# Arranging only the first job's head pairs on TensorE, and staging the other pairs of keys, key difference and first queries through DRAM

## What was changed

Only head pairs 0 and 1, those of job 0, are arranged on TensorE: 4 arrangements of 2 banks in attention (and the 2 that precede it, as before) instead of 16 with 44 banks. All six sources (queries 3, keys 3, 2, 1 and 0, gap) are written with their six products to DRAM (768 KB each) and read back into head pairs 2 to 7 (576 KB each), by SyncE's queue, in a fixed order before that queue's other work of layer 0. Job 0's units wait for the arrangements, units of later jobs for the staging of what they read. The ones are loaded in two pieces, head pairs 2 to 7 at the start and 0 and 1 after the last arrangement. ScalarE's first exponential waits until all six writes have landed. The planner's estimates of arrivals change, and with them the order of events it finds.

```diff
--- before.py
+++ after.py
@@ -95,13 +95,13 @@
         place += count
 
 
-def stage_spread_parts(sp, rows_of, parts_dram, chunk, staged):
+def stage_spread_parts(sp, home, parts_dram, first, staged):
 
     spread = parts_dram.rearrange("(l h b d) r t -> h b (d r) l t", h=2, b=2, d=D)
-    for side in range(2):
+    for side, begin in ((0, first), (1, 0)):
         for half in range(2):
-            home = rows_of(half, slice(64 * half, 64 * half + SCORE_ROWS), chunk)
-            sp.dma_start(home[:, 4 * side:4 * side + 4], spread[side, half]).then_inc(staged, 16)
+            rows = home[64 * half:64 * half + SCORE_ROWS]
+            sp.dma_start(rows[:, 4 * side + begin:4 * side + 4], spread[side, half][:, begin:]).then_inc(staged, 16)
 
 
 def stage_parts(sp, rows_of, parts_dram, chunk, staged):
@@ -111,8 +111,8 @@
         sp.dma_start(rows_of(half, slice(64 * half, 64 * half + SCORE_ROWS), chunk), by_half[half]).then_inc(staged, 16)
 
 
-def layer0_front(core, ps, c, x_chunks, first_weights, others, weights, qs, ks, rows_of, wqkv, bias, bias_v, bout, w_fc,
-                 w_proj, fbT, v, x, xn, cols, tern, m1, values, parts, places, tables, q_parts_dram, q_staged, gap):
+def layer0_front(core, ps, c, x_chunks, first_weights, others, weights, qs, ks, ones, wqkv, bias, bias_v, bout, w_fc,
+                 w_proj, fbT, v, x, xn, cols, tern, m1, values, parts, places, tables, q_parts_dram, q_staged, early_dram, early_staged, gap):
 
 
 
@@ -151,6 +151,8 @@
     arranged, taken, late_chain, late_split = (
         core.sem(f"p0_{n}") for n in ("arranged", "taken", "late_chain", "late_split"))
     stored = [core.sem(f"p0_stored{m}") for m in range(U - LATE)]
+    written = [core.sem(f"p0_written{e}") for e in range(len(EARLY))]
+    ones_there = core.sem("l0_ones_there")
     w = [w_fc[:], w_proj[:].rearrange("p (g d) -> p g d", g=G)]
     FIRST, WEIGHTS, OTHERS = 16 * len(first_weights), 16 * len(weights), 16 * len(others)
 
@@ -176,6 +178,29 @@
             sp.dma_start(dst, src).then_inc(w_landed, 16)
         for dst, src in others:
             sp.dma_start(dst, src).then_inc(landed, 16)
+        for half in range(2):
+            row = 64 * half + SCORE_ROWS
+            sp.dma_start(ks[row:row + SHIFT_ROWS, 2:], ones[:, 2:]).then_inc(ones_there, 16)
+
+        def write(e):
+            key = EARLY[e]
+            if key == "gap":
+                sp.wait_ge(gap_split, 1)
+                write_parts(sp, early_dram[e], gap_parts, K_RUNS, written[e])
+            else:
+                u = PROJECTED.index(key)
+                sp.wait_ge(split, u + 1)
+                write_parts(sp, early_dram[e], parts[:, u], K_RUNS if key[0] else Q_RUNS, written[e])
+
+        def stage(e):
+            key = EARLY[e]
+            home = gap["keys"] if key == "gap" else ks[:, :, columns_of(key[1])] if key[0] else qs[:, key[1]]
+            sp.wait_ge(written[e], STORED)
+            stage_spread_parts(sp, home, early_dram[e], 2, early_staged[e])
+
+        for task, e in TRANSFERS_EARLY:
+            (write if task == "write" else stage)(e)
+        sp.wait_ge(ones_there, 32)
 
     def scalar(act):
         x_load(act, 1)
@@ -283,7 +308,7 @@
         sp.wait_ge(late_split, m + 1)
         write_parts(sp, q_parts_dram[:, :, columns_of(n)], late_parts[:, m % 2], Q_RUNS, stored[m])
         sp.wait_ge(stored[m], STORED)
-        stage_spread_parts(sp, rows_of[0], q_parts_dram[:, :, columns_of(n)], n, q_staged[n])
+        stage_spread_parts(sp, qs[:, n], q_parts_dram[:, :, columns_of(n)], 0, q_staged[n])
 
     def late_splits(pool, m):
 
@@ -491,7 +516,7 @@
         before = [SIDES[m][0:2] for m in range(n) if SIDES[m][2]]
         return freed(*before[-1]) if SIDES[n][2] and before else None
 
-    return programs, tern_made, biased, (sides, side_bank, arrange, late_splits, late_transfers)
+    return programs, tern_made, biased, (sides, side_bank, arrange, late_splits, late_transfers), [(sem, STORED) for sem in written]
 
 
 BANKS, RING = 7, 4
@@ -504,7 +529,7 @@
     ACT_OP, ACT_COLUMN, ACT_TAIL = 50, 1 / 1.2, 120
     DVE_OP, DVE_COLUMN, DVE_TAIL = 64, 1 / 0.96, 90
     MAXIMA, LOADED, CLEAR, SQUARE, RECIPROCAL = 900, 2400, 700, 1500, 250
-    ONES, COLD = 3000, 1.0
+    ONES, COLD = 3000, 1.3
     WHOLE = {"turn": (60, P), "norm": (220, P), "flip": (900, CH), "proj": (900, CH), "fc": (900, CH), "lora": (900, CH), "pr": (900, CH),
              "sums": (3800, P), "applied": (500, P), "turned": (120, OWN), "output": (450, OWN)}
 
@@ -620,11 +645,11 @@
         if key[0] == "q" and key[1] != ORDER[0]:
             return self.arrives[key]
         if n:
-            return state.homes[-1] if len(state.homes) == len(self.homes) else NEVER
+            return self.arrives[key]
         for place, (home, pairs) in enumerate(self.homes):
             if home == key and pairs[0] == 0:
                 return state.homes[place] if place < len(state.homes) else NEVER
-        return self.arrives[key]
+        return 0
 
     def operands(self, state, n, unit):
         if not self.homes:
@@ -913,10 +938,12 @@
 
 
 FIRST_PAIRS, SECOND_PAIRS, OTHER_PAIRS = (0, 1), (2, 3), (4, 5, 6, 7)
-ARRANGED = (((1, 2), FIRST_PAIRS), ((0, 3), OTHER_PAIRS), ((1, 1), FIRST_PAIRS), ((0, 3), SECOND_PAIRS), ((1, 3), OTHER_PAIRS),
-            ("gap", FIRST_PAIRS), ((1, 3), SECOND_PAIRS), ((1, 0), FIRST_PAIRS), ((1, 2), OTHER_PAIRS), ((1, 2), SECOND_PAIRS),
-            ((1, 1), OTHER_PAIRS), ((1, 1), SECOND_PAIRS), ("gap", OTHER_PAIRS), ("gap", SECOND_PAIRS), ((1, 0), OTHER_PAIRS),
-            ((1, 0), SECOND_PAIRS))
+ARRANGED = tuple((key, (0, 1)) for key in ((1, 2), (1, 1), "gap", (1, 0)))
+
+
+EARLY = ((0, 3), (1, 3), (1, 2), (1, 1), "gap", (1, 0))
+TRANSFERS_EARLY = (("write", 0), ("write", 1), ("write", 2), ("stage", 0), ("stage", 1), ("write", 3), ("stage", 2), ("write", 5), ("write", 4),
+                   ("stage", 3), ("stage", 5), ("stage", 4))
 M1_SEEN = 15
 TRANSFERS, LAST_SPLIT = (60, 74, 92), 80
 HOMES = tuple((key if key == "gap" else ("qk"[key[0]], key[1]), pairs) for key, pairs in ARRANGED)
@@ -961,7 +988,7 @@
 EVERY = Plan(CH, ORDER,
              every_unit,
              [[(t, max(0, t - TC * cq) * P, P if t >= TC * cq else 0) for t in range(TC * (cq + 1))] for cq in range(NC)],
-             {("q", 3): 0, ("k", 3): 0, ("k", 2): 0, ("q", 2): 60000, ("q", 1): 70000, ("q", 0): 80000, "fc": 28000, "pr": 36000},
+             {("q", 3): 20000, ("k", 3): 25000, ("k", 2): 30000, ("k", 1): 40000, ("k", 0): 45000, "gap": 45000, ("q", 2): 60000, ("q", 1): 70000, ("q", 0): 80000, "fc": 28000, "pr": 36000},
              network=[unit for n in ORDER
                       for unit in (*[("up", n, g) for g in range(F0 // P)], *[("down", n, i) for i in range(TC)])], search=(SEARCH, 700, 1.0), homes=HOMES, sides=SIDES)
 
@@ -992,7 +1019,7 @@
 
 
 def attention(nc, core, ps, tag, plan, c, qs, ks, values, masks, wo, base, out, q_staged, k_staged, probs,
-              more_loads=None, loads_after=None, before=None, base_ready=None, network=None, others=None, aside=None, roots=None, gap=None, sides=None, ones=None, ctx_cols=None):
+              more_loads=None, loads_after=None, before=None, base_ready=None, network=None, others=None, aside=None, roots=None, gap=None, sides=None, ones=None, ctx_cols=None, parts_written=(), early_staged=None):
 
 
 
@@ -1050,7 +1077,7 @@
 
         if plan.homes and (key[0] != "q" or key[1] == ORDER[0]):
             if n:
-                return exped, plan.at["arrange", last_keys, len(HOMES[-1][1]) - 1] + 1
+                return early_staged[EARLY.index(key if key == "gap" else ("qk".index(key[0]), key[1]))], 2 * STAGED
             steps = [e for e, (home, pairs) in enumerate(plan.homes) if home == key and pairs[0] == 0]
             return (exped, plan.at["arrange", steps[0], 1] + 1) if steps else None
         return {"q": q_staged, "k": k_staged}[key[0]][key[1]]
@@ -1097,7 +1124,7 @@
                     sp.wait_ge(exped, plan.at["arrange", e, len(HOMES[e][1]) - 1] + 1)
                     for half in range(2):
                         row = 64 * half + SCORE_ROWS
-                        sp.dma_start(ks[row:row + SHIFT_ROWS], ones).then_inc(ones_placed, 16)
+                        sp.dma_start(ks[row:row + SHIFT_ROWS, 0:2], ones[:, 0:2]).then_inc(ones_placed, 16)
                 if kind == "unit" and units[e][0] == "turn":
 
                     n = units[e][1]
@@ -1291,6 +1318,9 @@
                 before["scalar"](act)
             for kind, e in events:
                 if kind == "scores":
+                    if e == 0 and sides:
+                        for sem, value in parts_written:
+                            act.wait_ge(sem, value)
                     k, s = e // SB, e % SB
                     skip = groups[k][1][1]
                     half, prs = heads_of(s)
@@ -2124,6 +2154,8 @@
         q_parts_dram = core.dram("q_parts", (P, PRODUCTS, OWN), BF16)
```

(12 more changed lines are left out.)

## The computation

```python
x = L0_attn_x
xn = _layernorm(x)
# attention of layer 0, H, D = 16, 8, on every core
qkv = (xn @ Wqkv + bqkv).reshape(B, S, 3, H, D)
q, k, v = qkv[:, :, 0], qkv[:, :, 1], qkv[:, :, 2]
scores = einsum('bthd,bshd->bhts', q, k / sqrt(D)) + causal_mask      # -10000 above the diagonal
context = einsum('bhts,bshd->bthd', softmax(scores), v)
x = x + context.reshape(B, S, E) @ Wout + bout + ternary_ffn(xn)
...
# layer 1: linear attention, softmax attention with rope, mixture of 8 experts, top 2
```

## Where the time went without the edit

| | |
|---|---|
| median of 3 runs | 657.4 us (657.11 to 658.69) |
| the profiled execution's own time | 654.46 us |
| span of its slowest core, core 5 | 652.7 us (all cores: 642.2 to 652.7) |
| granted TensorE clock of core 5 over the span | 0.897 |
| busy: TensorE matmuls | 585.0 us (90%) |
| busy: VectorE | 488.8 us (75%) |
| busy: ScalarE | 447.7 us (69%) |
| busy: GpSimd | 132.5 us (20%) |

### Profiler output for the unedited kernel

One profiled execution on the slowest core, in us unless ns is written; L12 is line 12 of the kernel. 1 busy time (PEld: TensorE's weight loads), 2 busy tenths in 40 slices (PEclk: granted clock), 3 DMA queues, 4 the chain that ended last, 5 costly groups with the idle time before them and its releaser, 6 DMA issues. The chain is left out here.

```text
span 652.7 us, 13483 instructions; the slowest of 8 cores (642.2 to 652.7 us)
## 1 busy us (share of the span) xinstructions
PE 585.0 (90%) x5122; PEld 273.0 (42%) x5122; DVE 488.8 (75%) x1063; ACT 447.7 (69%) x1016; POOL 132.5 (20%) x179
## 2 busy tenths in 40 slices
PE   4879889999999999999999999949776688989598
PEld 2223423334233443423333444516654134665497
DVE  5698569898989898898898788773485778751444
ACT  3668669999989998999988778842145036646142
POOL 4593103101120022012111231363243000000000
PEclk9658969999999999999999999975798558996699
DMA  6000074100000000000003000000339403140000
GB/s 155 2 0 2 10 177 114 34 2 2 2 2 2 2 1 2 2 2 3 1 13 119 3 1 4 3 1 2 83 108 237 112 6 99 49 140 11 0 2 9
DMA packets 27705, 24.69 MB, mean 38 GB/s; under 512 B 6868, under 2 KB 25956, under 8 KB 27380
## 3 DMA queue, kind: packets, MB, share of 16 engines
q1 hardware_dynamic: 23448, 16.48, 10.3%
q10 hardware_dynamic: 4192, 7.34, 3.5%
HBM read 17.64 MB, written 6.03 MB: 36 GB/s over the span
## 5 line engine op out<-in xcount | busy, mean ns | idle before, releaser
L1301 ACT ACTIVATE a_probs<-psum 128x512 f32<-128x512 f32 (+8 forms) x768 | 330.9, 530 | 92.9 <-PE psum L1235 54.1
L1399 DVE TENSOR_REDUCE a_part_max<-psum 128x1 f32<-128x512 f32 (+4 forms) x504 | 325.2, 701 | 51.1 <-PE psum L1178 36.4
L1168 PE MATMUL psum<-ks,queries 48*128 48x512 bf16 (+3 forms) x676 | 177.6, 376 | 14.7 <-DVE a_part_max L1399 7.1
L1229 PE MATMUL psum<-queries,ks 50*128 50x512 bf16 (+15 forms) x896 | 181.0, 326 | 7.9 <-DMA queries<-a_max_rows 7.0
L1251 PE MATMUL psum<-a_probs,values 128*9 128x512 f32 (+15 forms) x1792 | 173.2, 475 | 9.4 <-POOL a_probs L1351 9.0
L1168 PEld LDWEIGHTS psum<-ks,queries 48*128 48x128 bf16 x676 | 48.7, 95 | 125.8 <-DVE a_part_max L1399 87.4
L1229 PEld LDWEIGHTS psum<-queries,ks 50*128 50x128 bf16 x896 | 59.0, 95 | 96.7 <-ACT a_probs L1301 61.3
L1351 POOL TENSOR_SCALAR_AFFINE_SELECT a_probs<-a_probs 128x512 f32<-128x512 f32 x64 | 40.8, 637 | 144.5 <-ACT a_probs L1301 144.2
L1251 PEld LDWEIGHTS psum<-a_probs,values 128*9 128x9 f32 x1792 | 30.0, 90 | 53.6 <-issue 32.9
L1178 PE MATMUL psum<-future,rows 64*128 64x64 bf16 (+2 forms) x384 | 44.8, 223 | 0.0
L1396 DVE CUSTOM_DVE_ANT_0 xn<-psum,xn 128x512 f32<-128x512 f32 x60 | 38.5, 687 | 5.7 <-ACT xn L1319 3.6
(11 more groups left out here) (223 smaller groups left out, 618.9 us busy)
## 6 DMA issues: line engine op xcount, KB each, us to landing
ks<-parts SPq DMA_DIRECT2D x8, 384.0 KB, 6.6
queries<-first_q_parts SPq DMA_DIRECT2D x12, 192.0 KB, 4.1
queries<-in_tables ACTq DMA_DIRECT2D x1, 2048.0 KB, 8.8
parts<-parts SPq DMA_DIRECT2D x4, 384.0 KB, 4.0
gates<-in_wg ACTq DMA_DIRECT2D x1, 1536.0 KB, 6.9
ups<-in_wu ACTq DMA_DIRECT2D x1, 1536.0 KB, 6.8
first_q_parts<-p_spare SPq DMA_DIRECT2D x3, 384.0 KB, 5.4
parts<-parts SPq DMA_DIRECT2D x4, 256.0 KB, 4.2
```

Source lines behind the costliest of these rows:

```text
L1168: ins = pe.matmul(ps[:, bank + b, m * w:(m + 1) * w], qs[rows(half, False), cq, 2 * j + pr, i * P:(i + 1) * P], ks[rows(half, False), 2 * ...
L1229: ins = pe.matmul(bank[:, m, skip:W], ks[rows(half, True), 2 * j + pr, t * P:(t + 1) * P], qs[rows(half, True), cq, 2 * j + pr, skip:W], s ...
L1301: act.activation(probs[:, k % RING, half, prs[0]:prs[-1] + 1, skip:W], ps[:, bank_of(b), :].rearrange("p (h q) -> p h q", h=HB)[:, :, skip:W],
L1399: dve.tensor_reduce(part_max[live, b, :, kc].rearrange("p (h m i) -> p h m i", h=2, m=2)[:, halves[0]:halves[-1] + 1, prs[0]:prs[-1] + 1, ...
```

## Timing with the edit

The kernel now needs 1.2% less time.

The changed kernel takes 650.5 us (median of 4 runs, 648.29 to 652.86) beside 658.05 us for the kernel before (four runs too, one more than above): a ratio of 0.988, interval 0.983 to 0.993. It is faster by some 8 us.

What follows compares the result with a forecast made beforehand. TensorE's work and idle time ahead of 110 us were taken as the bound: 13 us of work off, less 3 us for a queue wait and 1 us for a lower clock, 9 us net, giving 648.5 us, range 640 to 657.

Steps and rivals of the forecast that it cites:

- the sum: Layer 0 ahead of 110 us: 13 us of TensorE work off, 3 us and 1 us given back, 9 us net.
- Step 1: Layer 0 from 110 us on: TensorE busy 318.7 us of 320, so savings must be its work or idle time earlier.
- Step 2: TensorE ahead of 110 us: 108 of 144 arranging matmuls removed, 13.4 us of work, taken as 13 us off the time.
- Step 3: Later jobs no longer tied to the last copy, ended at 77.5 us; job 0's scores can follow its maxima sooner; no size.
- Step 4: DMA staging of 8.3 MB: estimated 40 to 48 us, begun at about 22 us, ended at 62 to 70 us.
- The fear that eight cores staging at once would halve the rate: Staging ends beyond 90 us, TensorE stalls on job 1's operands and job 0's maxima, about 665 us; slower had chance 0.15.
- Step 5: Job 0's first scores on TensorE: start at about 72 us instead of 84.1 us, 12 us sooner.
- Step 6: Ahead of job 0's first scores: its maxima queue behind the staging transfers, a wait costing 3 us.
- Step 7: TensorE's granted clock ahead of 110 us: stays lower while TensorE does less, costing 1 us.

## Review

### Why the prediction was right in its time and wrong in its cause

The time was forecast at 648.5 us, 640 to 657, and measured at 650.5 us. What moved it was not what the sum counted, so that the time came out so near is luck.

**The main cause.** The kernel gained 8 us by two small parts of the change: the number in the planner that counts matmuls ahead of the first scores 1.3 times as long, which gave another order of events, and the rows of ones (the two further rows of the keys, beside which the row maxima stand in the queries) loaded in two pieces, so that the row maxima, which the first scores wait for, no longer queue behind the large one. Both put into the kernel before, with all its arrangements kept and nothing more staged through DRAM, gave a ratio of 0.983 (0.977 to 0.989); the whole change gave 0.988 (0.983 to 0.993). The number alone gave 0.992 (0.988 to 0.996). The two pieces alone gave 1.000 (0.995 to 1.004), because in the old order the larger piece of ones still sat in the queue ahead of the row maxima, whose packets started when it was done (78.2 us; 80.1 us behind the whole load in the kernel before). The changed kernel without the number gave 0.997 (0.994 to 1.001). With and without the number, three pairs of kernels differ by 0.8%, 0.9% and 1.6%, always the same way. Whether the removed arrangements, with the staging that replaces them, help or harm by a few tenths of a per cent is not resolved. Three things stay open. The changed kernel with its ones loaded whole was not run, so the worth of the two pieces is known from the kernel before alone (0.992 without them, 0.983 with them, both with the number). Only the value 1.3 was tried, so how much any other order that the search might find would gain or lose is not known. And with the number alone the first scores came no sooner (84.5 us on the median core for 83.8) and the stretch behind them was 1.6 us shorter; what in the new order brings the gain was not found.

**Step 1, the layer is full of TensorE work from 110 us on, so only what lies ahead counts: held.** TensorE was busy 318.7 us of 320 there before and 318.2 us after. On the median core the first scores came 5 us sooner, and the last normalisation of the layer 4.3 us (454.6 and 450.3 us).

**Step 2, 13 us of TensorE work come off and the time falls by them: mis-sized, and credited wrongly.** The arranging matmuls went from 17.8 to 7.5 us, 10.3 us less, as those that stayed ran mostly at the lower clock. This work was counted as if it were the gain. In the kernel with both small parts and all 144 arranging matmuls (20.1 us) the first scores came at 74.7 us on the median core, 4 us sooner than in the changed kernel. Before the change part of this work stood where TensorE would otherwise have been idle: with the work gone, core 5's TensorE was idle for 10.7 us between 20 and 57 us, where it was idle for 5.0 us before.

**Step 3, later jobs are untied from the last arrangement: no effect.** The planner takes the maxima in order of the jobs, and in both traces of core 5 job 1's first maxima follow job 0's turned maxima (78.31 us before, 81.10 us after). Permission to start sooner was worth nothing where the order did not use it, and the kernel with both small parts, whose later jobs still wait for the last arrangement, is at least as fast.

**Step 4, staging ends at 62 to 70 us and holds nothing up: held.** On core 5 the last transfers were issued at 60.2 to 62.3 us and the DMA engines were idle from 70 to 80 us. The fear that eight cores staging at once would halve the rate did not come true: 0.50 of the DMA engines' time moved 115 GB/s on core 5 from 57 to 75 us, and 0.51 moved 159 GB/s from 20 to 57 us, where 0.50 had moved 119 GB/s from 75 to 110 us in the kernel before.

**Step 5, the first scores at 72 us, 12 us sooner: missed.** They came at 78.9 us on the median core and 83.4 us on the latest, 5.0 and 6.4 us sooner. On core 5, whose 84.1 us the forecast started from, they came at 83.4 us, 0.7 us sooner. The sum of 9 us was not built on these 12 us either.

**Step 6, 3 us given back to a wait behind the staging queue: wrong in sign.** TensorE did not wait there after the change: on core 5 the last staging transfer was issued by 62.3 us, and the row maxima were issued at 80.5 us. The row of the first scores that the prediction rested on reads "3.48 <-DMA" in its bracket. It is a wait of the kernel before, gone after: row maxima held behind the load of ones. With the number alone, where the ones come last, the wait was 8.2 us. The row was read for its start time and not for its bracket.

**Step 7, 1 us for a lower clock: too small.** Between 57 and 75 us core 5 ran at 0.81 before and 0.50 after, and TensorE, busy all 18 us there, limited the stretch. All eight cores of the changed kernel were at 0.50 from 25 to 55 us; before, the clock rose to about 0.8 between 30 and 35 us and six of eight cores were at 1.00 from 50 to 55 us. In the changed kernel it rose later and at a different time on each core: on the three at full speed by 60 us the first scores came at 74.9 to 76.6 us, on the three at 0.50 until 75 us at 80.8 to 83.4 us, 4.2 to 8.5 us later. What the lower clock cost in all was not measured by itself. The time is the slowest core's, so the late clock of one core is paid in full. The Trainium skill ("TensorE: Matmul & The Clock Gate", section "What's actually happening") says that the throttled clock is the default and that activity releases it. The traces agree in direction, with less TensorE work and a later release. But 34 filler matmuls, put into the changed kernel where its TensorE waited for VectorE, which raised TensorE's busy time from 17.9 to 21.0 us of 25 on core 0, left its clock at 0.50 there and the kernel at 0.995 (0.991 to 0.999).

**What the sum left out.** The planner's factor went from 1.0 to 1.3 in one line of the diff, and the prediction gave it no term. Nor did it give one to the ones in two pieces.

**Two runs that would have misled alone.** Putting 72 of the 108 removed matmuls back into the changed kernel cost 2% of its time, and putting 36 copies back on ScalarE cost 1.5%. Both are what this work costs at points that the order was not planned for. Only the kernel before with the other two parts of the change shows that all of the removed work, planned, costs nothing that these runs can resolve.

### What to carry to other kernels

Where a search fixes the order of events, a change of its cost numbers is a change of the kernel (here 0.8% of the time for one number): time it alone, before the work that was removed beside it is given the credit. Putting removed work back into the new kernel shows the slack of its chain; putting the other parts of the change into the old kernel shows whether the removal was needed. And when a row of the chain is quoted for its start time, read its bracket too: an idle time ended by a DMA is a term of the sum, and a late load ahead of it on the same queue may be its cause, as the load of ones was here.

### What the runs showed of the hardware that was not expected

- Two DMAs that write only two partitions each, 64 KB apiece, were slow for their size, and held what was queued behind them. In the kernel before (core 7) their four packets of 32 KB ran two at a time from 75.5 to 80.1 us, 4.6 us for 128 KB or 28 GB/s (other transfers of that kernel moved 119 GB/s with the engines half busy), and the row maxima's packets started only then. In the kernel with the planner's number alone (core 5) they first waited for three loads issued ahead of them and ran from 76.4 to 80.6 us; the scores began 8.7 us after their issue. Row maxima of 4 KB a piece were there within 2.95 us with nothing ahead of them, and within 5.1 us when a piece of the ones was queued ahead. The Trainium skill ("DMA: Bandwidth & Descriptors", section "Why a DMA increments its semaphore by 16 and not by 1") says that a DMA uses the largest number of engines, up to 16, that divides the slowest dimension of both its patterns, which for two partitions would be two. The traces agree in that no more than two of these packets ran at once.
- A VectorE subtraction with both inputs in SBUF took 4.30 us instead of 0.68 while GpSimd ran one addition of 4.49 us. It began at 45.42 us, the addition ended at 49.17 us, and the subtraction ended at 49.72 us, so it was held rather than slowed. Three reductions from PSUM, the last of which ended at 45.5 us with the addition under way since 44.68, took 0.62 us each and were not held. The Trainium skill ("SBUF — State Buffer", section "Who interferes with whom") says that only the port pair that the two engines share causes contention, that it is an exclusive lock, and that a VectorE instruction with two SBUF inputs contends with a GpSimd instruction that reads SBUF; the trace agrees.
- In the changed kernel the granted clock came back some 20 us apart on cores that compute the same layer 0 from the same data: core 7 was at 0.81 from 55 to 60 us, core 5 at 0.84 from 75 to 80 us, and the first scores followed (74.9 and 83.4 us).
